# Pairwise products of forty embedding fields: jobs of half of e for four fields, with the halves added on GpSimd and VectorE

## The edit

A job of the new kind ("unit") takes one pair of fields on the f side, as before, but four fields on the e side with half of e (32 values) each, so that u's 128 partitions are four fields by 32. A job of the other half follows it. Their two products can be added elementwise; the sum tile then yields four pairs. If they are not added, both tiles go through the sum and are added in PSUM. `fold_by` says which engine adds which two products: neither, VectorE or GpSimd. The added pair is written over the first product, in place. The e-side operand is laid out as four fields by 32 partitions, which four DMAs per pair copy from the transposed pair (`q_sb`). Pairs within four fields go as two jobs ("cross", "inner") whose tiles are not added. There are 200 jobs per quarter as before. Sums run six jobs behind in batches of two rounds (a round is the four unit jobs that share four e fields and four f fields), `prod` has 20 slots, and GpSimd's gathers of the quarters after the first are issued one by one at set jobs, in one order with its adds. The first layer's seven blocks are split in two parts (four and three) at two positions.

```diff
-FULL = [(p, k) for p in range(1, PAIRS) for k in range(p)]
-EXTRAS = PAIRS // 2
-NFULL = len(FULL)
-JOBS = NFULL + EXTRAS
-CHUNK = 10
+QUADS = FIELDS // 4
+Q = E // 2
+
+
+
+
+
+JOB_LIST = []
+START = []
+for _G in range(QUADS):
+    START.append(len(JOB_LIST))
+    JOB_LIST += [("unit", 2 * _G + h, g, half) for g in range(_G) for h in range(2) for half in range(2)]
+    JOB_LIST += [("cross", 2 * _G + 1, _G, 0), ("inner", 2 * _G + 1, _G, 0)]
+JOBS = len(JOB_LIST)
+START.append(JOBS)
...
-PROD_SLOTS = 10
-SLOTS = 16
-BLOCK_TILES = 4 * SLOTS
-TILES = 2 * NFULL + EXTRAS
-KT = -(-TILES // BLOCK_TILES)
+PROD_SLOTS = 20
+DENSE_ROW = 112
+DMA = 16
+Z_LAG = 6
+
+
+
+ROUNDS = []
+for _G in range(QUADS):
+    ROUNDS += [(START[_G] + 4 * g, 4, 4) for g in range(_G)] + [(START[_G] + 4 * _G, 2, 2)]
...
+def make_batches():
+
+    out, first = [], 0
+    for n in range(1, len(ROUNDS) + 1):
+        if n == len(ROUNDS) or n - first == 2 or PLACES[n][0] != PLACES[first][0]:
+            out.append((first, n))
+            first = n
+    return out
+
+
+BATCHES = make_batches()
 NB = len(BATCHES)
+
+
+def batch_jobs(b):
+    lo, hi = BATCHES[b]
+    return ROUNDS[lo][0], ROUNDS[hi - 1][0] + ROUNDS[hi - 1][1]
...
+UNIT_ENDS = [n for n in range(JOBS) if JOB_LIST[n][0] == "unit" and JOB_LIST[n][3] == 1]
+ORDER = {n: order for order, n in enumerate(UNIT_ENDS)}
+
+
+def fold_by(t, n):
+
+    order = ORDER[n]
+    if t == 0 and n < 100:
+        return "vector" if order // 2 % 2 else None
+    if t == QUARTERS - 1 and n > 90:
+        return "vector" if order % 4 == 1 else "pool"
+    return (None, None, "pool", "vector", "pool", "pool", "vector", "pool")[order % 8]
+
+
+def folds(t, n, who):
+
+    return sum(fold_by(at, m) == who for at in range(t + 1) for m in UNIT_ENDS if at < t or m <= n)
 
 
 def pair_position(t, p):
 
+    G, h = divmod(p, 2)
     if t == 0:
-        return 0 if p < 2 else first_job(p) if p < 7 else min(first_job(p) - 2, max(45 + 6 * (p - 10), 34))
-    return t * JOBS - 62 + 7 * p
-
-
-def h1_position(t, m):
-    return (t + 1) * JOBS + 12 + 4 * m
+        return START[G] if G < 3 else START[G] - 6 + 3 * h
+    return t * JOBS + ((-14, -10, -9, -5, 0, 3, 7, 11)[p] if p < 8 else START[G] - 12 + 4 * h)
+
+
+def gather_position(t, p, n):
+
+    if t == 0:
+        return 0
+    return t * JOBS + (9 * p - 100 if p < 8 else 8 * p - 74) + n
...
+            def spread_pair(t, p):
+                G, h = divmod(p, 2)
+                if G == QUADS - 1:
+                    return
+                sp.wait_ge(x_taken, x_number["pair", t, p] + 1)
+                if t > 0:
+
+                    sp.wait_ge(prod_ready, (t - 1) * JOBS + START[QUADS - 1] + 4 * G + 4)
+                for f in range(2):
+                    for half in range(2):
+                        rows = 32 * (2 * h + f)
+                        sp.dma_start(emb_t[rows:rows + Q, G, half, :],
+                                     q_sb[E * f + Q * half:E * f + Q * half + Q, q_slot(t, p), :]
+                                     ).then_inc(spread[q_slot(t, p)], DMA)
...
+            for j in range(END):
+                for t, p, n in gathers_at[j]:
+                    if t == 1 and p == 0 and n == 0:
+                        pool.wait_ge(ids_rest_loaded, DMA)
+                    gather(t, p, n)
+                t, n = divmod(j, JOBS)
+                if n in UNIT_ENDS and fold_by(t, n) == "pool":
+                    pool.wait_ge(prod_ready, j + 1)
+                    low = prod[:, (j - 1) % PROD_SLOTS, :, :]
+                    nc.gpsimd.tensor_tensor(low, low, prod[:, j % PROD_SLOTS, :, :], ALU.add
+                                            ).then_inc(pool_folded, 1)
...
+            def fold(j):
+                dve.wait_ge(prod_ready, j + 1)
+                low = prod[:, (j - 1) % PROD_SLOTS, :, :]
+                nc.vector.tensor_tensor(low, low, prod[:, j % PROD_SLOTS, :, :], ALU.add
+                                        ).then_inc(vector_folded, 1)
+
+            for j in range(END):
+                t, n = divmod(j, JOBS)
+                if j >= PROD_SLOTS:
+
+                    at, m = divmod(j - PROD_SLOTS, JOBS)
+                    if m == batch_jobs(BATCH_OF[m])[0]:
+                        dve.wait_ge(summed, at * NB + BATCH_OF[m] + 1)
+                kind, p, g, half = JOB_LIST[n]
+                if kind == "unit" and p == 2 * g + 2 and half == 0:
+                    for of in (2 * g, 2 * g + 1):
+                        dve.wait_ge(spread[q_slot(t, of)], spreads(t, of) * 4 * DMA)
+                dve.wait_ge(u_ready, j + 1)
+                slot = j % PROD_SLOTS
+                if kind == "unit":
+                    nc.vector.tensor_tensor(
+                        prod[:, slot, :, :], u[:, j % U_SLOTS, :, :],
+                        emb_t[:, g, half:half + 1, :].to_broadcast([P, 2, QB]), ALU.mult).then_inc(prod_ready, 1)
+                elif kind == "cross":
+                    s = q_slot(t, 2 * g)
+                    nc.vector.tensor_tensor(
+                        prod[:, slot, :, :], u[:, j % U_SLOTS, :, :],
+                        q_sb[:, s:s + 1, :].to_broadcast([P, 2, QB]), ALU.mult).then_inc(prod_ready, 1)
+                else:
+                    nc.vector.tensor_tensor(prod[0:E, slot, 0, :], u[0:E, j % U_SLOTS, 0, :],
+                                            q_sb[0:E, q_slot(t, 2 * g), :], ALU.mult)
+                    nc.vector.tensor_tensor(prod[E:P, slot, 0, :], u[E:P, j % U_SLOTS, 1, :],
+                                            q_sb[E:P, q_slot(t, 2 * g + 1), :], ALU.mult).then_inc(prod_ready, 1)
+                if n > 0 and n - 1 in UNIT_ENDS and fold_by(t, n - 1) == "vector":
+                    fold(j - 1)
...
-                w = w_sb[:, g % W_SLOTS, at, :]
-                if n < NFULL:
-                    p, k = FULL[n]
-                    if k == 0:
-                        pe.wait_ge(x_taken, x_number["pair", t, p] + 1)
-                    low, high = p, p
+                w = w_sb[:, c % W_SLOTS, at, :]
+                kind, p, g, half = JOB_LIST[n]
+                if n in START or kind == "cross" or kind == "unit" and p % 2 and g == 0 and half == 0:
+                    pe.wait_ge(x_taken, x_number["pair", t, p] + 1)
+                if kind == "inner":
+                    nc.tensor.matmul(u[:, j % U_SLOTS, 1, :], w[0:E, :], q_sb[0:E, q_slot(t, p), :],
+                                     start=True, stop=True)
+                    nc.tensor.matmul(u[:, j % U_SLOTS, 0, :], w[E:P, :], q_sb[E:P, q_slot(t, p - 1), :],
+                                     start=True, stop=True).then_inc(u_ready, 1)
                 else:
-                    s = n - NFULL
-                    low, high = 2 * s + 1, 2 * s
-                first, second = (0, 1) if n < NFULL else (1, 0)
-                nc.tensor.matmul(u[:, j % U_SLOTS, first, :], w[0:E, :], emb_t[0:E, t % 2, low, :],
-                                 start=True, stop=True)
-                nc.tensor.matmul(u[:, j % U_SLOTS, second, :], w[E:P, :], emb_t[E:P, t % 2, high, :],
-                                 start=True, stop=True).then_inc(u_ready, 1)
+                    nc.tensor.matmul(u[:, j % U_SLOTS, 0, :], w[0:E, :], q_sb[0:E, q_slot(t, p), :],
+                                     start=True, stop=True)
+                    nc.tensor.matmul(u[:, j % U_SLOTS, 1, :], w[E:P, :], q_sb[E:P, q_slot(t, p), :],
...
             def sum_batch(t, b):
                 lo, hi = BATCHES[b]
-                pe.wait_ge(prod_ready, t * JOBS + hi)
-                first = job_tiles(lo)[0]
-                if first % BLOCK_TILES == 0 and t * KT + first // BLOCK_TILES > 0:
-                    pe.wait_ge(z_copied, t * KT + first // BLOCK_TILES)
-                for n in range(lo, hi):
-                    for half, i in enumerate(job_tiles(n)):
-                        _, slot, a = z_place(i)
-                        last = slot == SLOTS - 1 or i + 4 >= TILES
-                        mm = nc.tensor.matmul(z_ps[32 * a:32 * a + 32, :], ones[:, 30 - 2 * slot:62 - 2 * slot],
-                                              prod[:, (t * JOBS + n) % PROD_SLOTS, half, :],
-                                              start=(slot == 0), stop=last)
+                first, end = batch_jobs(b)
+                pe.wait_ge(prod_ready, t * JOBS + end)
+                if folds(t, end - 1, "pool"):
+                    pe.wait_ge(pool_folded, folds(t, end - 1, "pool"))
+                if folds(t, end - 1, "vector"):
+                    pe.wait_ge(vector_folded, folds(t, end - 1, "vector"))
+                z_block = PLACES[lo][0]
+                if (lo == 0 or PLACES[lo - 1][0] != z_block) and t * KT + z_block > 0:
+                    pe.wait_ge(z_copied, t * KT + z_block)
+                for r in range(lo, hi):
+                    job, n_jobs, need = ROUNDS[r]
+                    row = PLACES[r][1]
+                    unit = n_jobs == 4
```

(190 more changed lines are left out.)

48 lines of the change are left out of this document (16 added, 32 removed).

## The computation

```python
e = jnp.stack([tbl_0[ids[:, 0]], ..., tbl_39[ids[:, 39]]], axis=1)      # (2048, 40, 64)
p, q = e[:, rowidx], e[:, colidx]                                       # all pairs row < col
z = jnp.einsum('bie,fie,bif->bi', p, param, q)                          # (2048, 780)
h = jnp.concatenate([z, dense_ctx], axis=1)
h = jnp.maximum(h @ W_top1 + b_top1, 0.0)                               # 796 -> 512
h = jnp.maximum(h @ W_top2 + b_top2, 0.0)                               # 512 -> 256
y = h @ W_top3                                                          # 256 -> 1
```

## Baseline

| what | value |
|---|---|
| median of three runs | 1361.1 us (1360.48 to 1361.64) |
| the profiled execution | 1361.15 us, its span 1359.4 us |
| TensorE matmuls busy | 1304.5 us, 96% |
| VectorE busy | 938.8 us, 69% |
| GpSimd busy | 604.2 us, 44% |
| ScalarE busy | 84.7 us, 6% |
| chain that ended last | 93% TensorE: 53% the jobs' matmuls (L365), 27% the sums (L380) |
| granted TensorE clock | 0.992 of full speed |

### Its profile

How to read it: one execution, slowest core, us unless ns; L and a number is a source line. 1 busy time by engine, 2 the same in 40 slices (tenths; PEclk the granted TensorE clock), 3 DMA queues, 4 the chain that set the end, 5 groups by cost and what they waited for, 6 DMA issues and landing times.

```text
span 1359.4 us, 16091 instructions
## 1 busy us (share of the span) xinstructions
PE 1304.5 (96%) x6944; PEld 455.0 (33%) x6944; DVE 938.8 (69%) x841; ACT 84.7 (6%) x137; POOL 604.2 (44%) x644
## 2 busy tenths in 40 slices
PE   1599999999999999999999999999999999999989
PEld 0233333333333333333333333333333333333323
DVE  0367778877744788877854578887883477888870
ACT  0000000000001000000000100000000100000001
POOL 7777777777774650057753572017772000000000
PEclk9899999999999999999999999999999999999999
DMA  3323222223211221122311131112221011111100
GB/s 95 104 58 85 66 66 84 66 66 85 65 45 37 64 78 39 59 59 65 85 41 51 39 82 50 40 63 66 66 84 30 21 40 57 41 58 40 39 1 0
DMA packets 33502, 77.40 MB, mean 57 GB/s; under 512 B 12244, under 2 KB 12628, under 8 KB 33304
## 3 DMA queue, kind: packets, MB, share of 16 engines
q1 hardware_dynamic: 12816, 55.22, 12.0%
q0 software_dynamic: 20480, 21.01, 7.8%
q10 hardware_dynamic: 136, 0.14, 0.1%
HBM read 76.32 MB, written 0.01 MB: 56 GB/s over the span
## 4 chain that ended last, share of the span: by engine, by line
PE 93%; POOL 3%; issue 1%; DVE 1%; DMA 1%; ACT 0%; DVEq 0%
PE u L365 53%; PE z_ps L380 27%; PE x_ps L390 5%; POOL nat L233 3%; PE x_ps L344 3%; PE u L390 2%; PE x_ps L396 2%; PE u L367 1%; DVE prod L332 1%; PE u L442 1%; DMA nat<-in_tbl,ids_sb 0%; PE x_ps L402 0%; DVE prod L330 0%; DMA ids_sb<-in_ids 0%; PE x_ps L447 0%
## 5 line engine op out<-in xcount | busy, mean ns | idle before, releaser
L325 DVE TENSOR_TENSOR prod<-u,emb_t 128x1024 f32<-128x1024 f32 x760 | 883.2, 1218 | 373.6 <-PE u L367 372.1
L233 POOL DMA_INDIRECT nat<-in_tbl,ids_sb x640 | 604.0, 944 | 434.5 <-PE x_ps L344 244.9
L365 PE MATMUL u<-emb_t,w_sb 64*128 64x512 f32 x1600 | 768.4, 612 | 6.4 <-ACT emb_t L250 3.8
L367 PE MATMUL u<-emb_t,w_sb 64*128 64x512 f32 x1600 | 768.6, 612 | 0.0
L365 PEld LDWEIGHTS u<-emb_t,w_sb 64*128 64x128 f32 x1600 | 275.0, 187 | 441.0 <-issue 240.8
L380 PE MATMUL z_ps<-prod,ones 128*32 128x512 f32 x3120 | 377.0, 598 | 1.2 <-DVE prod L332 1.2
L367 PEld LDWEIGHTS u<-emb_t,w_sb 64*128 64x128 f32 x1600 | 274.9, 187 | 0.0
L380 PEld LDWEIGHTS z_ps<-prod,ones 128*32 128x32 f32 x3120 | 81.7, 109 | 270.6 <-issue 132.8
L344 PE MATMUL x_ps<-ident,nat 128*128 128x128 f32 x320 | 54.7, 296 | 41.9 <-DMA nat<-in_tbl,ids_sb 41.9
L250 ACT ACTIVATE emb_t<-x_ps 128x512 f32<-128x512 f32 x80 | 47.9, 599 | 623.0 <-PE x_ps L344 623.0
L390 PE MATMUL x_ps<-z_t,w_sb 128*128 128x512 f32 x168 | 75.3, 600 | 0.0
(11 more groups left out here) (16 smaller groups left out, 24.3 us busy)
## 6 DMA issues: line engine op xcount, KB each, us to landing
w_sb<-in_w_chunks SPq DMA_DIRECT2D x80, 640.0 KB
nat<-in_tbl,ids_sb POOLq DMA_INDIRECT x640
w_sb<-in_w SPq DMA_DIRECT2D x1, 1792.0 KB, 8.7
w_sb<-in_w SPq DMA_DIRECT2D x1, 512.0 KB, 9.4
ids_sb<-in_ids SPq DMA_DIRECT2D x1, 240.0 KB, 4.5
z_t<-in_dense_t ACTq DMA_DIRECT2D x4, 32.0 KB, 2.4
ids_sb<-in_ids SPq DMA_DIRECT2D x1, 80.0 KB, 1.9
ident<-in_identity SPq DMA_DIRECT2D x1, 64.0 KB, 2.1
```

The costliest lines, as they stand in the source:

```text
L233: nc.gpsimd.indirect_dma_start(out=nat[:, g % NAT_SLOTS, n, c % 2, :], out_offset=None, in_=tables[c], in_offset=bass.IndirectOffsetOnAxis ...
L325: nc.vector.tensor_tensor(prod[:, slot, :, :], u[:, j % U_SLOTS, :, :], emb_t[:, t % 2, k:k + 1, :].to_broadcast([P, 2, QB]), ALU.mult).th ...
L365: nc.tensor.matmul(u[:, j % U_SLOTS, first, :], w[0:E, :], emb_t[0:E, t % 2, low, :], start=True, stop=True)
L367: nc.tensor.matmul(u[:, j % U_SLOTS, second, :], w[E:P, :], emb_t[E:P, t % 2, high, :], start=True, stop=True).then_inc(u_ready, 1)
```

## Forecast, written ahead of the run

TensorE was taken to bound the kernel where the change acts; 120 us fewer sums gave about 1,255 us with VectorE near TensorE's pace, and GpSimd's adds in line with gathers raised it to 1,315 us, range 1,250 to 1,375.

## On the chip

Slower: a run takes 6.0% more time than it did.

The changed kernel took 1443.98 us (median of four runs, 1443.06 to 1444.67) against 1361.37 us before: 1.0605 times the time, 95% interval 1.0592 to 1.0618. It is 83 us slower, where a gain of some 46 us was forecast.

What follows compares the result with a forecast made beforehand.

Steps and rivals of the forecast that it cites:

- short sums, VectorE's adds free: Whole kernel: 124 fewer sets of sum tiles, VectorE near TensorE's pace; about 1,255 us before GpSimd's line is counted.
- GpSimd's 168 adds by themselves: GpSimd's adds in fixed order with its gathers, TensorE waiting for them; 60 us on top of 1,255 us.
- TensorE's new pace: Per job after the change: VectorE gains 122 us, reaching some 1,060 us or 1.36 us per job, about level with TensorE.
- the last quarter's second half: Stretch without gathers, where the forecast expected the last quarter to gain more than the middle ones; no size given.
- The price of a GpSimd add: Each GpSimd add: bounded at 1.2 to 2.4 us, leaning upper; 1.9 us is free, 2.5 us eats the gain.
- the credit for the buffers: In a middle quarter, the buffers were to give back some 16 us of the time of gathers, adds and other jobs.
- a middle quarter: Quarter with 160 gathers and 36 adds of x us: 230 + 36x us, against about 322 before, never under 300.
- the other side: Rival: GpSimd's adds take 2.7 us or more or wait on VectorE's, gathers fall behind; about 1,385 us; slower 0.21.
- The saving on TensorE: Sum matmuls: 266 of 390 sets remain, 124 fewer at 0.967 us each; 120 us less, all on TensorE's path.

## Looking back

### Why the prediction was wrong

**The main cause.** GpSimd had to make its adds in one fixed line with its gathers, and so made them late; TensorE stood still for them, and late adds collided with VectorE's. With GpSimd's adds left out (and the sums as short as in the changed kernel) the kernel took 1,330.2 us, with the gathers of the later quarters left out and all adds kept 1,330.6 us, with both in line 1,444.0 us: 114 us, more than the whole loss of 83. Of these, 89 us are GpSimd's lateness by itself (with the sums short in both, 1,372.4 us without VectorE's adds against 1,283.2 us with no adds at all), and 25 us come on top only when VectorE adds as well.

**Where the 129 us between 1,315 and 1,444 lie.** The forecast put the kernel without GpSimd's adds, but with the short sums and VectorE's adds, at 1,255 us, and the adds on GpSimd at 60 more. Each part was too small:

| step of the forecast | forecast | measured | missing |
|---|---|---|---|
| short sums, VectorE's adds free | 1,255 us | 1,283 us with no adds | 28 |
| VectorE's 100 adds beyond that | none named | 47 us | 47 |
| GpSimd's 168 adds by themselves | 60 us | 89 us | 29 |
| both engines adding | none | 25 us | 25 |

**VectorE's adds were counted as free.** This is the largest step that failed. The forecast put VectorE at 1.36 us per job, "about TensorE's new pace" (its own 1,060 us over 800 jobs are 1.33), and gave a floor of 1,255 us, without a wait of one engine for the other. VectorE's 100 adds cost 47 us even without collisions (1,330.2 against 1,283.2 us, both without GpSimd's adds). With them TensorE's job matmuls waited 32.1 us for a product of VectorE, without them 1.8 us, although VectorE was busy for only 78% of the span. That the three slots between the two are too few to even this out is likely; no run changed their number. In the last quarter's second half, where no gather is left and a gain was expected, the changed kernel took 135 us from job 700 to job 799, against 137 before and 125 with VectorE's adds left out.

**The price of a GpSimd add was right, the credit for the buffers was not.** The forecast took up to 2.4 us for an add and leaned to the upper half; it measured 2.37 us. The Trainium skill (GPSIMD Engine Reference, section 3.1) gives 4,497 ns for 2,048 elements, by estimate 2.25 us for 1,024; the trace is 5% above that. The forecast then summed, for a middle quarter, 200 us of gathers, 36 adds in line with them and 46 us of other jobs, less 16 us that the buffers give back: with 2.37 us an add 315 us, and 331 without the credit. Counted by the ends of the products of jobs 200 and 600, a middle quarter took 334 us with GpSimd's adds alone, 303 with no adds and 350 with both. The two stretches with gathers took 289 us with GpSimd's adds alone, 285 by the sum, and the other jobs 45. So it is the credit of 16 us that failed: GpSimd's adds alone cost 31 us a quarter, twice the forecast.

The trace without VectorE's adds shows where. The stretch with 64 gathers and 16 adds took 114 us against 93 with no adds, and GpSimd waited 0.1 us in it: it was full there. The stretch with 96 gathers and 19 adds took 175 us against 165, although GpSimd waited 18.5 us in it, so that the sum, in which GpSimd is full in both, is near the measured time in part by luck. In the changed kernel an add of GpSimd began on average 2.8 us after its product and up to 10.9 us (by the starts of the adds and the ends of the products in the trace), and a sum that comes six jobs later then waited up to 8.3 us, while at other times GpSimd waited 169 us in all for products. GpSimd's total (1,045 us busy and 177 us of gaps in 1,443) shows neither the full stretch nor the late adds. How much another order of gathers and adds would save was not tried.

**The collisions were named only as the other side.** The forecast's way to a slower kernel, adds late and waiting for each other, was the one that came, at 1,444 us instead of its 1,385. In the changed kernel 38 of VectorE's 100 adds overlapped one of GpSimd's and took 2.71 us on average, the other 62 took 1.21 us. The 25 us that only both engines together cost go with these collisions; no run kept the late adds of both engines without them. The Trainium skill (SBUF — State Buffer, Who interferes with whom, and Summary: rules for kernel authors) says that a VectorE instruction with two SBUF inputs contends with a GpSimd instruction that reads SBUF, and that the later one waits for the whole of the other. The trace agrees: a VectorE add begun 0.56 us after a GpSimd add of 2.35 us took 2.89 us, while the products, with one input in PSUM, stayed at 1,214 ns.

**What held, and what the floor lacked.** The saving on TensorE was real, but of 120 us forecast 78 reached the time when nothing was added (1,283.2 against 1,361.3). The forecast counted 0.967 us for each set of sums that goes. With no adds the 266 sets that stay took 275 us, 1.03 us each, so that the sums fell from 377 us by 102 and not by 120. (1,361 less 120 is 1,241; the other 14 us of the 1,255 the forecast did not work out.) About 5 us were lost at the start (job 40 was done at 124 us against 119 before), whose reason was not tried. The rest probably lies with the longer batches of sums: with no adds and 400 sets, batches of one round instead of two saved 28 us (1,398.8 to 1,371.2). That was not tried with the 266 sets, whose batches are shorter (at most 2.78 us in place of 3.64).

### What to carry to other kernels

Before work is put on an engine that looks idle, ask what stands ahead of it in that engine's line. Add up the engine's whole work for each stretch, not for the kernel: where it was full, the buffers here gave nothing back, and where it was not, adds still came too late. An engine brought near the pace of the one it feeds is no longer free: 100 adds of 1.21 us cost 47 us here on an engine that was busy for 78% of the time. To size a cost, leave out one engine's part with everything else kept, and then both: half a change, as when only one of the two pairs of products of a round is added, may save nothing and then measures something else.

### What the runs showed of the hardware

- A gather on GpSimd is lengthened by a VectorE add of two SBUF operands. With no adds on either engine it took 0.945 us on average and at most 1.08. With VectorE's adds alone (and the sums as short as in the changed kernel) 46 of 640 took more than 1.1 us, 1.65 on average and up to 2.0, and each of the 46 overlapped a VectorE add.
- The granted clock was 0.96 of 2.4 GHz over the changed kernel (0.992 before). After the standstill of 8.34 us the next 16 matmuls of a sum took 3.21 us, where 16 took 1.92 us before: a stall of TensorE cost more than its own length. The stretch around it (PE, PEld, DVE, ACT and POOL busy, then the clock, the DMA share and GB/s) shows 0.83, so that part of it was at the lower level of 1.2 GHz:

```profile
860.00:880.00 20.00, 11.27 (x50) 3.34 (x48) 12.23 (x11) 0.00 (x0) 17.05 (x14) 0.83 0.19 50
```
